# State-space scan on one Trainium2 core: the drives of three of sixteen states move to TensorE

### What does this kernel compute?

```python
h = _L0_tok_ref(x, ...)                                  # (64, 248, 64)
h = h + _L0_attn_ref(_layernorm(h, axis=-1), ...)        # the Mamba block, below
h = h + _L0_ffn_ref(_layernorm(h, axis=-1), ...)
h = h + _L1_attn_ref(h, ...)
h = h + _L1_ffn_ref(h, ...)

# in _mamba: u, z, Bm, Cm come from projections and a convolution of x
dt = jax.nn.softplus(jnp.einsum('blr,er->ble', dt_in, dt_proj_w) + dt_proj_b)
A = -jnp.exp(A_log)

def step(h, inp):
    dt_t, B_t, C_t, u_t = inp
    dA = jnp.exp(dt_t[..., None] * A)                            # the decay of each state
    h = dA * h + (dt_t * u_t)[..., None] * B_t[:, None, :]       # the drive of each state
    y = jnp.einsum('bds,bs->bd', h, C_t)
    return (h, y)
_, ys = jax.lax.scan(step, h0, (T(dt), T(Bm), T(Cm), T(u)))
y = jnp.swapaxes(ys, 0, 1) + D_param * u
y = y * _silu(z)
return jnp.einsum('ble,de->bld', y, out_proj_w)
```

### What was edited?

- States 8, 11 and 14 get their drive from TensorE: `dt*u` of a pair is turned (8 transposes, through PSUM, copied by ACT into `dtuT`), and per state eight matmuls multiply blocks of 124 steps of it with diagonal matrices of B into `shared_ps`. The scan reads the drive there.
- ACT lays the diagonals: 4 activations of 124x124 for each of the three states, scaled by columns of B, which three DMAs per pair fetch as single elements (124 x 4 each).
- The decays of these three states go to SBUF (`decay_sb`) and not to PSUM.
- GpSimd makes the drives of 4, 6 and 15 where it made 5, 10 and 15; DVE makes 10 drives per pair where it made 13.
- The B half of the broadcast rows isn't loaded for the three states; `project` comes ahead of the D term, and shares its PSUM with the drives and transposes.

```diff
--- before.py
+++ after.py
@@ -781,12 +781,16 @@
 
     DEPTH = 4
     RING = 8
-    POOL_DRIVES = (5, 10, 15)
+    POOL_DRIVES = (4, 6, 15)
+    PE_DRIVES = (8, 11, 14)
+    BLOCKS = PAIR // HALF
     LEAD = 4
     EARLY = 3
-    DVE_DRIVES = [n for n in range(STATES) if n not in POOL_DRIVES]
-    NDVE, NPOOL = len(DVE_DRIVES), len(POOL_DRIVES)
+    DVE_DRIVES = [n for n in range(STATES) if n not in POOL_DRIVES + PE_DRIVES]
+    NDVE, NPOOL, NPE = len(DVE_DRIVES), len(POOL_DRIVES), len(PE_DRIVES)
     LAST = DVE_DRIVES[-1]
+    BEHIND = {1: 8, 6: 11, 9: 14}
+    LAID_BEHIND = {1: 0, 2: 1, 8: 2}
     with Scope(nc, "scan") as sc:
         slots, halves = range(SLOTS), range(KH)
         a_log, a_neg = sc.sb("a_log", [P, KH, STATES]), sc.sb("a_neg", [P, KH, STATES])
@@ -806,8 +810,13 @@
         dtu_ps = sc.ctx.enter_context(nc.psum_tensor("scan.dtu_ps", [P, KH, 512], F32))
         decay_ps = [sc.bank(f"decay_ps{k}") for k in halves]
         decay = [bank[:, 0:PAIR].rearrange("p (b t) -> p b t", b=2) for bank in decay_ps]
+        decay_sb = [sc.sb(f"decay_sb{k}", [P, PAIR]) for k in halves]
+        kept_decay = [tile[:, :].rearrange("p (b t) -> p b t", b=2) for tile in decay_sb]
         y_ps = [sc.bank(f"y_ps{k}") for k in halves]
-        out_ps = sc.bank("out_ps")
+        shared_ps = sc.ctx.enter_context(nc.psum_tensor("scan.shared_ps", [P, KH, 512], F32))
+        dtuT = sc.sb("dtuT", [P, KH, BLOCKS, P])
+        bT = [sc.sb(f"bT{s}", [P, NPE, BLOCKS]) for s in slots]
+        diag = [sc.sb(f"diag{j}", [P, BLOCKS, HALF]) for j in range(NPE)]
 
         weights_in, a_ready, zeroed = (sc.sem(n) for n in ("weights_in", "a_ready", "zeroed"))
         primed, diag_ready = sc.sem("primed"), sc.sem("diag_ready")
...
@@ -838,8 +850,20 @@
                                  spill[bass.ds(number(t, s), 1)].rearrange("a p x k c -> (a p) (x k c)")
                                  ).then_inc(ins_in[s], 16)
 
+                def load_columns(t, s):
+
+                    for j, n in enumerate(PE_DRIVES):
+                        sp.dma_start(bT[s][0:HALF, j, :],
+                                     rates[bass.ds(number(t, s), 1), n, 0, :].rearrange("a (q t) -> t (a q)", t=HALF),
+                                     allow_slow_non_contiguous=True).then_inc(bT_in[s], 16)
+
                 def load_rates(t, s, n):
 
+                    if n in PE_DRIVES:
+                        sp.dma_start(bc[n % RING][:, 1, :],
+                                     rates[bass.ds(number(t, s), 1), n, 1, :].broadcast_to([P, PAIR])
+                                     ).then_inc(bc_in[n % RING], 16)
+                        return
                     sp.dma_start(bc[n % RING][:, :, :].rearrange("p x c -> p (x c)"),
                                  rates[bass.ds(number(t, s), 1), n:n + 1].rearrange("a n x c -> (a n) (x c)")
                                  .broadcast_to([P, 2 * PAIR])).then_inc(bc_in[n % RING], 16)
@@ -847,6 +871,8 @@
                 def refill(t, s, n):
 
                     sp.wait_ge(parted, number(t, s) * STATES + n + 1)
+
+                    sp.sem_inc(asked, 1)
                     if n + RING < STATES:
                         load_rates(t, s, n + RING)
                     elif not is_job(t, s, PAIRS - 1):
@@ -863,8 +889,10 @@
                     if not is_job(t, s, 0):
 
                         sp.wait_ge(gated_ready, number(t, s) * KH)
+                        sp.sem_inc(asked, 1)
                         if not is_job(t, s, PAIRS - 1):
                             load(*job_after(t, s))
+                            load_columns(*job_after(t, s))
                         store(*job_before(t, s))
                     for n in range(EARLY + 2, STATES):
                         refill(t, s, n)
@@ -873,6 +901,8 @@
                 for n in range(RING):
                     load_rates(0, 0, n)
                 load(0, 1)
+                for s in slots:
+                    load_columns(0, s)
                 all_jobs(sp, PAIRS, pair)
                 store(TURNS - 1, 1)
                 for s in slots:
@@ -893,28 +923,65 @@
 
                 def project(t, s):
 
-                    pe.wait_ge(out_kept, number(t, s))
+                    if not is_job(t, s, PAIRS - 1):
+
+                        pe.wait_ge(turned_kept, (number(t, s) + 2) * KH)
+
+                    pe.sem_inc(seen, 1)
                     for half in range(2):
                         for b in range(2):
                             for k in halves:
                                 at = b * L + half * HALF
-                                last = pe.matmul(out_ps[0:HALF, (2 * half + b) * D:(2 * half + b + 1) * D],
+                                last = pe.matmul(shared_ps[0:HALF, 0, (2 * half + b) * D:(2 * half + b + 1) * D],
                                                  gated[k][:, at:at + HALF], half_out[:, k, :], start=(k == 0),
                                                  stop=(k == KH - 1))
                     last.then_inc(out_done, 1)
 
+                def turn(t, s, k):
+
+                    pe.wait_ge(dtu_ready, number(t, s) + 1)
+                    if not is_job(t, s, 0):
+                        pe.wait_ge(scanned, ((number(t, s) - 1) * STATES + PE_DRIVES[-1]) * KH + KH + k + 1)
+                    for q in range(BLOCKS):
+                        last = pe.transpose(shared_ps[0:HALF, k, q * P:(q + 1) * P],
+                                            dtu[s][:, k, q * HALF:(q + 1) * HALF], ident[:, :])
+                    last.then_inc(turned, 1)
+
+                def make_drive(t, s, n):
+
+                    j = PE_DRIVES.index(n)
+                    pe.wait_ge(laid, (number(t, s) * NPE + j + 1) * BLOCKS)
+                    if j == 0:
+                        pe.wait_ge(turned_kept, (number(t, s) + 1) * KH)
+                        pe.wait_ge(out_kept, number(t, s))
+                    else:
+                        pe.wait_ge(scanned, (number(t, s) * STATES + PE_DRIVES[j - 1] + 1) * KH + KH)
+
+                    pe.sem_inc(seen, 1)
+                    for k in halves:
+                        for q in range(BLOCKS):
+                            last = pe.matmul(shared_ps[:, k, q * HALF:(q + 1) * HALF], dtuT[0:HALF, k, q, :],
+                                             diag[j][0:HALF, q, :], start=True, stop=True)
+                        last.then_inc(pe_driven, 1)
+
                 def pair(t, s):
                     if not is_job(t, s, 0):
 
                         pe.wait_ge(gated_ready, number(t, s) * KH)
+                        project(*job_before(t, s))
                     pe.wait_ge(ins_in[s], t * 16 + 16)
                     for k in halves:
 
                         pe.matmul(y_ps[k][:, 0:PAIR], d_diag[k][:, :], ins[s][:, U, k, :], start=True, stop=False)
-                    if not is_job(t, s, 0):
-                        project(*job_before(t, s))
                     for n in range(STATES):
                         add_up(t, s, n)
+                        if n in BEHIND:
+                            make_drive(t, s, BEHIND[n])
+                        if n == 12 and not is_job(t, s, PAIRS - 1):
+                            for k in halves:
+                                turn(*job_after(t, s), k)
+                for k in halves:
+                    turn(0, 0, k)
                 all_jobs(pe, PAIRS, pair)
                 pe.wait_ge(gated_ready, PAIRS * KH)
                 project(TURNS - 1, 1)
@@ -936,18 +1003,40 @@
 
                 def feed(t, s, n):
 
-                    count = number(t, s) * STATES + n
+                    if n in PE_DRIVES:
+                        j = PE_DRIVES.index(n)
+                        before = number(t, s) * STATES + PE_DRIVES[j - 1] - (STATES if j == 0 else 0)
+                        if j == 0 and is_job(t, s, 0):
+                            before = -1
+                    else:
+
+                        before = number(t, s) * STATES + n - (2 if n - 1 in PE_DRIVES else 1)
                     for k in halves:
                         dt = ins[s][:, DT, k, :].rearrange("p (b t) -> p b t", b=2)
-                        act.wait_ge(scanned, count * KH + k - KH + 1 + KH)
-                        act.activation(decay[k][:, :, 1:L], dt[:, :, 1:L], ACT.Exp,
+                        act.wait_ge(scanned, (before + 1) * KH + k + 1)
+                        act.activation((kept_decay if n in PE_DRIVES else decay)[k][:, :, 1:L], dt[:, :, 1:L], ACT.Exp,
                                        scale=a_neg[:, k, n:n + 1]).then_inc(decay_ready, 1)
+
+                def keep_turned(t, s, k):
+
+                    act.wait_ge(turned, number(t, s) * KH + k + 1)
+                    act.activation(dtuT[0:HALF, k, :, :], shared_ps[0:HALF, k, :].rearrange("t (q c) -> t q c", q=BLOCKS),
+                                   ACT.Copy).then_inc(turned_kept, 1)
+
+                def lay(t, s, j):
+
+                    act.wait_ge(bT_in[s], (t + 1) * 16 * NPE)
```

(31 more changed lines are left out.)

### Where does the old version spend its time?

The page is one execution under the profiler, slowest core; times in us unless marked ns, Lnnn a source line. Parts: engine busy times, 40 slices in busy tenths (PEclk is TensorE's granted clock), DMA queues, the critical chain, the costliest instruction groups (busy, mean ns, idle before and its releaser), DMA issues. The chain is left out here.

```text
span 4139.6 us, 62126 instructions
## 1 busy us (share of the span) xinstructions
PE 3192.1 (77%) x16170; PEld 1883.3 (45%) x16170; DVE 3154.1 (76%) x4508; ACT 1765.4 (43%) x3289; POOL 2345.0 (57%) x1494
## 2 busy tenths in 40 slices
PE   7767775677777677777767576599989797699999
PEld 3433332233323223333323375487767676455555
DVE  5659997999999999999999676655545336565555
ACT  1216665444444444444444233355534333244433
POOL 4535666888999899898898575222211003122222
PEclk8878887998999999999999786699989997799999
DMA  2112334555555555555555222100010112333332
GB/s 59 60 48 113 138 138 181 180 194 189 203 203 200 190 197 191 192 201 196 191 194 198 66 82 66 28 23 23 21 30 21 29 35 55 69 72 71 76 74 56
DMA packets 199516, 471.05 MB, mean 114 GB/s; under 512 B 52520, under 2 KB 115352, under 8 KB 191256
## 3 DMA queue, kind: packets, MB, share of 16 engines
q1 hardware_dynamic: 199448, 470.23, 35.3%
HBM read 390.40 MB, written 79.74 MB: 114 GB/s over the span
## 5 line engine op out<-in xcount | busy, mean ns | idle before, releaser
L1056 POOL TENSOR_TENSOR scan.part<-scan.state,scan.bc 128x992 f32<-128x992 f32 x512 | 1158.9, 2288 | 166.1 <-DVE scan.state L1004 94.6
L890 PE MATMUL scan.y_ps<-scan.part,keep.ident 128*128 128x496 f32 x2048 | 966.3, 608 | 270.5 <-POOL scan.part L1056 270.5
L943 ACT ACTIVATE scan.decay_ps<-scan.ins,scan.a_neg 128x494 f32<-128x494 f32 x1024 | 689.9, 676 | 870.0 <-DVE scan.state L1004 870.0
L1004 DVE TENSOR_TENSOR_SCAN scan.state<-scan.decay_ps,scan.drive 128x496 f32<-128x496 f32 x832 | 929.7, 1166 | 0.0
L890 PEld LDWEIGHTS scan.y_ps<-scan.part,keep.ident 128*128 128x128 f32 x2048 | 369.8, 194 | 844.8 <-POOL scan.part L1056 532.3
L987 DVE TENSOR_TENSOR scan.drive<-scan.dtu_ps,scan.bc 128x992 f32<-128x992 f32 x416 | 483.6, 1163 | 7.2 <-ACT scan.dtu_ps L935 7.2
L2493 POOL TENSOR_TENSOR moe2.accT<-moe2.accT,moe2.wy 128x256 f32<-128x256 f32 x217 | 157.2, 724 | 442.5 <-DVE moe2.wy L2460 442.5
L2449 DVE TENSOR_SCALAR moe2.hid<-moe2.hid_ps,moe2.b 128x256 f32<-128x256 f32 x496 | 217.2, 479 | 190.0 <-PE moe2.hid_ps L2366 190.0
L2417 ACT ACTIVATE moe2.hid<-moe2.hid_ps,moe2.b 128x256 f32<-128x256 f32 x496 | 207.8, 470 | 342.4 <-PE moe2.hid_ps L2366 342.4
L2366 PE MATMUL moe2.hid_ps<-moe2.now,moe2.w 64*128 64x256 f32 x1984 | 284.0, 405 | 5.9 <-ACT moe2.now L2430 5.9
L913 PE MATMUL scan.y_ps<-scan.ins,scan.d_diag 128*128 128x496 f32 x128 | 114.9, 1053 | 215.2 <-DVE scan.gated L1011 192.1
(11 more groups left out here) (290 smaller groups left out, 5726.8 us busy)
## 6 DMA issues: line engine op xcount, KB each, us to landing
scan.bc<-rates SPq DMA_DIRECT2D x512, 496.0 KB, 4.4
scan.ins<-spill SPq DMA_DIRECT2D x32, 1488.0 KB, 8.1
spill<-min.kept SPq DMA_DIRECT2D x32, 992.0 KB, 3.8
moe2.gates<-spread SPq DMA_DIRECT2D x62, 512.0 KB, 6.2
spill<-min.steps SPq DMA_DIRECT2D x32, 496.0 KB
tok.xt<-xT SPq DMA_DIRECT2D x16, 512.0 KB, 8.6
tokens<-tok.h SPq DMA_DIRECT2D x16, 248.0 KB
tokens<-tok.xn SPq DMA_DIRECT2D x16, 248.0 KB
```

Source lines behind the costliest of these rows:

```text
L890: last = pe.matmul(y_ps[k][:, 0:PAIR], ident[:, :], part[n % DEPTH][:, k, :], start=False, stop=(n == STATES - 1))
L943: act.activation(decay[k][:, :, 1:L], dt[:, :, 1:L], ACT.Exp, scale=a_neg[:, k, n:n + 1]).then_inc(decay_ready, 1)
L1004: dve.tensor_tensor_scan(state[n % DEPTH][:, k, :], decay_ps[k][:, 0:PAIR], source[:, k, :], 0.0, ALU.mult, ALU.add).then_inc(scanned, 1)
L1056: pool.tensor_tensor(part[n % DEPTH][:, :, :], state[n % DEPTH][:, :, :], over_tiles(bc[n % RING][:, 1, :], KH), ALU.mult).then_inc(parted, 1)
```

### How long did it take before?

| what | value |
|---|---|
| median of 3 runs | 4136.6 us (4135.95 to 4136.73) |
| the profiled execution's own time | 4141.77 us |
| its span in the trace | 4139.6 us |
| busy, share of the span: PE, DVE, ACT, POOL | 77%, 76%, 43%, 57% |
| scan, POOL: product with C, 512 instructions | 1158.9 us busy, 2288 ns each |
| scan, DVE: recurrence on DVE's drives, 832 instructions | 929.7 us busy, 1166 ns each |
| scan, DVE: drives, 416 instructions | 483.6 us busy, 1163 ns each |
| scan, DVE: recurrence on POOL's drives, 192 instructions | 216.6 us busy, 1168 ns each |
| scan, PE: sums, 2048 instructions | 966.3 us busy, 608 ns each |
| scan, ACT: decays, 1024 instructions | 689.9 us busy, 676 ns each |

### What did the forecast say?

DVE was taken as the bound of the scan. Moving three drives saves 107 us; less 48 us for late TensorE and 8 us for start and DMA, the gain is 51 us: 4085 us, from 4030 to 4155 us.

### Did it help?

About level: a run takes 0.19% more time than it did.

The changed kernel took 4143.55 us (median of 20 runs, 4130.49 to 4158.73), beside 4136.91 us of the kernel before (20 runs, 4129.37 to 4140.5): ratio 1.0019, 95% interval 1.001 to 1.0028. The three drives left DVE, and the time did not fall. The profiled execution took 4143.64 us, its span is 4141.7 us.

The account below looks back on a forecast made before the run.

Parts of the forecast that it names:

- DVE is the bound, and three drives of about 1.11 us leave it: In the scan, DVE, always busy, loses 3 of 13 drives per pair: 3.3 us per pair, 107 us over 32 pairs.
- 1.5 us per pair taken off for late TensorE: In the scan, TensorE running behind makes DVE wait at times at scans 11 and 14, turned-step copy or gate: 48 us.
- TensorE has 44 us of work: TensorE's work per pair: moved states 8.3 us, turning 2.8, sums, D term, projection; it also idles 6.71 us before the gate.
- 8 us for start and DMA: Taken off the whole kernel's gain for its start and DMA: 8 us.
- The strongest way to the other side: Drives over 4.5 us a state, TensorE plus idle over 50 us per pair, late B/C rows: 4175 us; slower 0.17.

### Why was the prediction wrong?

**The main cause.** The forecast was a gain of 51 us, and the changed kernel took 4143.6 us beside 4136.9. The change saved DVE its three drives, and DVE then waited, because a new dependence closed a ring from the gate of one pair to the gate of the next that takes 50 us by itself: gate, projection and D term and first sum on TensorE, GpSimd's products of states 4 to 12 with C, TensorE's sum of state 12, the transposes of `dt*u`, ACT's copy of them (the turned step), the decays of state 0 that stand behind that copy on ACT, scans 0 to 2, gate. A pair took 50.04 us before, with DVE the bound, and 50.01 us after, with DVE idle for 2.8 us of it, 1.85 us of that ahead of scan 0. With the copies moved behind the decays of state 1 and nothing else changed, the kernel took 4072.3 us where the changed one took 4143.6 us, and a pair 47.7 us.

**DVE is the bound, and three drives of about 1.11 us leave it: right.** Drives start 1.08 us ahead of their scans, 7% less than they last and not 4%, so three are worth 3.25 us per pair; and a pair takes 50.04 us from gate to gate, where the prediction had 49.8. DVE's busy time in the same 1000 us and 20 pairs went from 1000.00 to 944.01 us, and with the copies moved its work came to 46.9 us a pair. There a pair fell by 2.3 us. The scan itself cost the same with its drive in PSUM (1170 ns) as in SBUF (1169 ns).

**1.5 us per pair taken off for late TensorE: the step that failed.** The prediction gave TensorE 44 us of work and 6.71 us of idle time per pair, which is 50.8 us and above the pair's 50, and yet took only 1.5 us off. It named the copy ahead of the next pair's first decay among the places where DVE could wait, but summed them as a few small stalls. The copy is no stall that slack absorbs. It joins the end of a pair's work on GpSimd and TensorE to the start of the next pair on DVE, and a ring's time is the sum of its parts, none of which showed as a wait on DVE before. The sum could have been made from rows: 9.9 us from scan 0 to the end of the gate, 24.6 us for 11 instructions of GpSimd, and the two stretches on TensorE. Of the other places that it named, scan 11 waited 1.8 us for TensorE in 20 pairs, scan 14 4.4 us for its decay from ACT, and the gate not at all within the stage. In all DVE waited 2.8 us a pair, where 1.5 us and a quarter of a us for start and DMA were set down.

**TensorE has 44 us of work: too high in one place, too low in another.** A moved state took 1.78 us (1237.06 to 1238.84 us) where the prediction had 2.8 us, and the turning is 8 instructions in 1.04 us where it had 16 in 2.8 us. But it priced the projection with 2.12 us, one row of it behind the D term, where the mean is 2.4 us (47.7 us for 20). Ahead of the D term, straight behind the idle time, it takes 3.54 us:

```profile
1226.36 3.54 PE L935 MATMUL scan.shared_ps<-scan.half_out,scan.gated 128*124 128x64 f32 x16 [5.99 <-DVE scan.gated L1113]
1229.69 3.62 PE L975 MATMUL scan.y_ps<-scan.ins,scan.d_diag 128*128 128x496 f32 x4
...
1226.00:1233.00 7.00, 6.64 (x20) 4.82 (x21) 7.00 (x8) 3.42 (x6) 5.45 (x3) 0.50 0.45 146
1233.00:1255.00 22.00, 22.00 (x83) 12.47 (x82) 21.38 (x20) 10.34 (x19) 18.06 (x8) 0.97 0.56 183
```

The last two lines are windows of the changed kernel, with the granted clock third from the end: 0.50 of full speed, 1.2 GHz, in the 7 us behind 5.99 us of idleness, and 0.97 in the 22 us after that. The Trainium skill says of this in TensorE: Matmul & The Clock Gate, Part 1: The HAM clock gate, that "the default state is throttled, and activity releases the throttle"; the trace agrees, with these two windows. With the D term put ahead of the projection the kernel took 4101.7 us, 42 us less than the changed one, although that order made ACT's copy of the projection hold up scan 5 (up to 2.6 us). The stretch from the gate to the first sum fell from 8.1 to 6.9 us; the rest of the gain came with shorter waits for rows and faster sums 11 and 12, which that run does not separate.

**8 us for start and DMA: far too low.** Three DMAs of 124 x 4 single elements, which fetch the columns of B, hold SyncE's queue for 7.69 us per pair, and the rows of B and C behind them are issued late: DVE waited 13.2 us in 20 pairs for them, and GpSimd 22 us ahead of its drives. In 18 of 28 pairs the sums of states 11 and 12 also ran slowly, 5.3 us from the start of sum 11 to the transposes in place of 4.0, partly at the lower clock (0.58 around sum 12 of one such pair). With the columns loaded for the first two pairs alone (the later drives of states 8, 11 and 14 then use the columns of other pairs) the kernel took 4073.0 us, GpSimd's wait was gone and the sums were fast in every pair. The hold is not a price of the elements alone: of three DMAs alike the first held the queue for 0.28 us, the second for 6.17 and the third for 0.86, behind a load of 1488 KB, and at the start of the scan, behind more loads, one held it for 15.29 us. The page DMA: Bandwidth & Descriptors of the Trainium skill, Rules for kernel authors, says that a last dimension with gaps becomes one descriptor per element. The packets under 512 bytes agree: 52520 before, 100520 after, 48000 more, where 32 pairs x 3 x 496 elements are 47616.

**Why two causes each give the whole back.** Both lie on one ring. Opening it (copies behind state 1) gives 71 us, shortening it (columns for two pairs alone) 71 us, and both together 69 us (4074.1 us), since at 47.7 to 47.8 us a pair what is left is DVE's own work of about 50.04 - 3.25 = 46.8 us, and waits of 0.8 to 0.9 us. These differ from run to run: for rows of B and C with the ring open, 0.65 us ahead of scan 0 with the ring shortened, 0.64 us ahead of scan 11 for TensorE with both, and in all of them 0.22 us ahead of scan 14. That they come out alike has no reason that a run shows.

**The strongest way to the other side** had three parts. Drives of over 4.5 us a state on TensorE: they took 1.78 us. TensorE's work and its idle time together over 50 us a pair: what came to 50 us was a ring of which TensorE does only a part, and without the copy's place in it a pair took 47.7. And single-element loads that delay the rows of B and C: that happened, and without those loads 71 us came back. So this way came true in part, at 50.0 us a pair and not 51.

**What stays open.** The whole kernel is 0.19% slower, some 7 us, though a pair is not. In the two profiled executions the last gate comes at 2315.41 us before and 2312.89 us after, and the rest of the kernel takes 1824.2 and 1828.8 us; no run tells where that comes from. The profiled execution before is itself 4.9 us above its median, so 50.04 and 50.01 us a pair can't be told apart. What makes sums 11 and 12 slow in some pairs isn't known: in the kernel before, 46 of 52 waits of about 2.55 us (800 to 2250 us) were followed by sums at full speed, and with the D term first one of 3.10 us was. Nor is it known how much of the queue's 7.69 us is due to the elements and how much to the load ahead of them. And the wait ahead of scan 5 was not taken away in a run with the D term first, so how much that order would give without it isn't known.

### What carries over to other kernels?

When work moves off the engine that bounds a stage, follow each new result through the in-order queues of the engines that copy it: a copy that stands in the queue ahead of the next round's first instruction ties the end of one round to the start of the next, and the round then takes the sum of that ring, however idle the engines look. Put such a copy behind the work that the next round needs first, and as late as its reader allows; one move of two copies was worth 71 us of 4144 here. Price an instruction that comes right behind an idle stretch of TensorE by rows that also stand behind one, and look at how long a DMA of single elements holds its queue in the place where it will stand, behind a large load for instance, and at what is issued behind it.

### What did the runs show that I had not expected?

- Three DMAs of 496 elements of 4 bytes hold the issuing queue for 7.69 us, and one of 1488 KB in long rows for 0.33 us. Of the three, alike in size, the second holds it for 5.7 to 6.3 us and the others for under 0.9 us; at the start of the scan a second one held it for 15.29 us.
- Behind a wait of 2.53 us on TensorE 8 instructions of sums took 5.42 us in one pair, and behind a wait of 2.52 us in the next pair two groups of four took 1.93 us each. The length of the wait does not decide it.
- `tensor_tensor_scan` with one operand in PSUM took 1166 to 1172 ns, whichever of decay and drive it was.
